# Query buffer ordered by pair of heads, and softmax shifts moved to their rows by one transfer

## The diff under test

`QQ` and its scratch `q_scr` are ordered by pair of heads, with self and context queries side by side, so that a row of one batch entry is one run of 8 KB (it was two of 4 KB). The four shift rows of a half are then one contiguous run of 4 KB each, and the shift tile takes 64 partitions by 128 in the order of that run; one transfer from `shift` to `QQ` replaces the write to `m_scr`, the wait, the read back, and the wait for it. The copy into `shift` waits for that transfer in place of the write to `m_scr`. The maxima are put in the new order, and their transpose works on 32 columns.

```diff
-        q_scr = dram("q_scr", [B, 2, QROWS, NP * T], BF16)
+        q_scr = dram("q_scr", [B, QROWS, NP, 2, T], BF16)
-        m_scr = dram("m_scr", [2 * B, NS, 32, P], BF16)
-        QQ = sb("QQ", [P, RING, 2, NP, T], BF16)
+        QQ = sb("QQ", [P, RING, NP, 2, T], BF16)
-        M = sb("M", [P, P])
-        shift = sb("shift", [32, NS, P], BF16)
+        M = sb("M", [P, 32])
+        shift = sb("shift", [32 * NS, P], BF16)
...
                 for run in QRUNS:
-                    sp.dma_start(QQ[run[0]:run[0] + run[2], bass.ds(b % RING, 1)].rearrange("r o y n t -> r (o y) (n t)"),
-                                 q_scr[bass.ds(b, 1), :, run[1]:run[1] + run[2], :]
-                                 .rearrange("o y r t -> r (o y) t")).then_inc(s_ldq, 16)
+                    sp.dma_start(QQ[run[0]:run[0] + run[2], b % RING].rearrange("r n y t -> r (n y t)"),
+                                 q_scr[b, run[1]:run[1] + run[2]].rearrange("r n y t -> r (n y t)")
+                                 ).then_inc(s_ldq, 16)
             def shifts(hf, b, half):
+
                 sp.wait_ge(s_n2, hf + 1)
-                sp.dma_start(m_scr[bass.ds(hf, 1)].rearrange("o i r q -> r (o i) q"), shift[:]).then_inc(s_mw, 16)
-                sp.wait_ge(s_mw, 16 * (hf + 1))
-                sp.dma_start(QQ[SHIFT:SHIFT + 2 * NS, bass.ds(b % RING, 1), :, 4 * half:4 * half + 4, :]
-                             .rearrange("i o y n t -> i (o y) (n t)"),
-                             m_scr[bass.ds(hf, 1)].rearrange("o i (h y r) q -> (o i h) y (r q)", h=2, y=2)
-                             ).then_inc(s_mr, 16)
-                sp.wait_ge(s_mr, 16 * (hf + 1))
+                sp.dma_start(QQ[SHIFT:SHIFT + 2 * NS, b % RING, 4 * half:4 * half + 4]
+                             .rearrange("r n y t -> r (n y t)"), shift[:]).then_inc(s_mr, 16)
...
             def shift1(hf):
                 act.wait_ge(s_mt, hf + 1)
-                if not isinstance(hf, int) or hf >= 1:
-                    act.wait_ge(s_mw, 16 * hf)
-                act.activation(shift[:, 0, :], pb(7)[0:32, 0:P], ACT.Copy, scale=-1.0).then_inc(s_n1, 1)
+                if hf >= 1:
+                    act.wait_ge(s_mr, 16 * hf)
+                act.activation(shift[0:32], pb(7)[0:32, 0:P], ACT.Copy, scale=-1.0).then_inc(s_n1, 1)
...
-                dve.scalar_tensor_tensor(out=shift[:, 1, :], in0=pb(7)[0:32, 0:P], scalar=-1.0,
-                                         in1=shift[:, 0, :], op0=ALU.mult, op1=ALU.subtract).then_inc(s_n2, 1)
+                dve.scalar_tensor_tensor(out=shift[32:64], in0=pb(7)[0:32, 0:P], scalar=-1.0,
+                                         in1=shift[0:32], op0=ALU.mult, op1=ALU.subtract).then_inc(s_n2, 1)
...
-                pe.transpose(pb(7)[:, 0:P], M[:], ident[:]).then_inc(s_mt, 1)
+                pe.transpose(pb(7)[0:32, 0:P], M[:], ident[:]).then_inc(s_mt, 1)
```

More of the change, by code:

```diff
@@ L257, in build @@
         s_n2 = sem("shift2_done")
-        s_mw = sem("shift_written")
         s_mr = sem("shift_rows_loaded")
@@ L339, in _ @@
             for ty in range(2):
-                sp.dma_start(q_scr[:, ty, SHIFT:QROWS, :].rearrange("b r t -> r b t"),
+                sp.dma_start(q_scr[:, SHIFT:QROWS, 4 * ty:4 * ty + 4].rearrange("b r n y t -> r b (n y t)"),
                              zrows[0:R].unsqueeze(1).to_broadcast([R, B, NP * T])).then_inc(s_init, 16)
@@ L357, in write_pieces @@
                         b = 2 * c + bb
-                        dst = k_scr[b] if j == 1 else q_scr[b, j // 2, 0:SHIFT]
-                        sp.dma_start(dst.rearrange("(i r) (n t) -> (r n) i t", i=3, n=NP),
-                                     piece[c % 2][:, j, :, bb * T:(bb + 1) * T]).then_inc(s_pw[c], 16)
+                        if j == 1:
+                            dst = k_scr[b].rearrange("(i r) (n t) -> (r n) i t", i=3, n=NP)
+                        else:
+                            dst = q_scr[b, 0:SHIFT, :, j // 2, :].rearrange("(i r) n t -> (r n) i t", i=3)
+                        sp.dma_start(dst, piece[c % 2][:, j, :, bb * T:(bb + 1) * T]).then_inc(s_pw[c], 16)
             def load(b):
@@ L469, in qq0 @@
             def qq0(i):
-                return QQ[:, i].rearrange("p y n t -> p (y n t)").bitcast(F32)
+                return QQ[:, i].rearrange("p n y t -> p (n y t)").bitcast(F32)
             def rstd_of(c):
@@ L896, in maxima @@
             def maxima(hf):
-                Mv = M[:, 0:32].rearrange("p (h y n u) -> p y h n u", y=2, h=2, n=4)
+                Mv = M[:].rearrange("p (h n y u) -> p y h n u", y=2, h=2, n=4)
                 dve.wait_ge(s_red, 8 * hf + 8)
@@ L1217, in pass1 @@
                 k2 = K[:, slot, hp].rearrange("p o h t -> p (o h) t")
-                q2 = QQ[:, slot, 0, hp].rearrange("p o t -> p (o t)")
-                qc2 = QQ[:, slot, 1, hp].rearrange("p o t -> p (o t)")
+                q2 = QQ[:, b % RING, hp, 0]
+                qc2 = QQ[:, b % RING, hp, 1]
                 kc2 = Kc[:, bass.ds(hp * B + b, 1)].rearrange("p o h t -> p (o h t)")
@@ L1245, in pass2 @@
                 k2 = K[:, slot, k].rearrange("p o h t -> p (o h) t")
-                q2 = QQ[:, slot, 0, k].rearrange("p o t -> p (o t)")
-                qc2 = QQ[:, slot, 1, k].rearrange("p o t -> p (o t)")
+                q2 = QQ[:, b % RING, k, 0]
+                qc2 = QQ[:, b % RING, k, 1]
                 b0, b1 = pb(2 + 2 * (k % 2)), pb(3 + 2 * (k % 2))
```

## What the kernel has to compute

```python
q = _heads(x @ Wq + bq); k = _heads(x @ Wk + bk); v = _heads(x @ Wv + bv)
att = jnp.where(causal, jnp.einsum('bhqd,bhkd->bhqk', q, k) * scale, -inf)
y = jnp.einsum('bhqk,bhkd->bhqd', softmax(att), v)
qc = _heads(x @ Wcq + bcq)
attc = jnp.einsum('bhqd,bhkd->bhqk', qc, kc) * scale      # kc, vc from the context
y = y + jnp.einsum('bhqk,bhkd->bhqd', softmax(attc), vc)
x = x + tanh(g_xattn) * (y @ Wp + bp)
# ffn: router softmax, argmax expert e, then per token
h = relu(xn @ W1[e] + b1[e]); x = x + tanh(g_ffn) * gate * (h @ W2[e] + b2[e])
```

## Where the time went without the edit

| what | value |
|---|---|
| median of 3 runs | 312.67 us (311.2 to 314.19) |
| profiled execution, its own time | 310.41 us |
| its span | 308.6 us |
| VectorE (DVE) busy | 233.4 us, 76% |
| TensorE (PE) busy | 224.2 us, 73% |
| DVE busy from 150 to 160 us | 9.90 of 10 us |
| share of the chain that ended last: DVE, DMA, PE | 45%, 15%, 15% |
| QQ<-q_scr, 512 KB, issue to landing | 5.1 us |
| m_scr<-shift, 16 KB, issue to landing | 2.5 us |
| xs_scr<-rcd,slot (scatter), issue to landing | 2.8 us |
| DVE z L952 waited for ACT rcd L728 | 2.5 us, once |

### Its profile

One profiled execution on the slowest core, in us unless ns is written; L12 is line 12 of the kernel. 1 busy time (PEld: TensorE's weight loads), 2 busy tenths in 40 slices (PEclk: granted clock), 3 DMA queues, 4 the chain that ended last, 5 costly groups with the idle time before them and its releaser, 6 DMA issues.

```text
span 308.6 us, 6535 instructions
## 1 busy us (share of the span) xinstructions
PE 224.2 (73%) x2047; PEld 158.4 (51%) x2047; DVE 233.4 (76%) x664; ACT 154.4 (50%) x275; POOL 149.9 (49%) x239
## 2 busy tenths in 40 slices
PE   0893634666698999889879888888552049999990
PEld 0461423334365655656546555655231039999980
DVE  2899998998979799899999999753536505766660
ACT  1682504102666555747547546698221028777750
POOL 5389580113524355447645565598546202444542
PEclk9999585957999999999999999999855559999996
DMA  6935699675025060611713410049700631333310
GB/s 178 138 38 153 160 178 337 151 147 158 27 68 114 18 161 6 152 28 39 171 25 94 106 39 2 7 129 335 226 34 34 172 78 54 90 105 93 85 29 10
DMA packets 26753, 32.15 MB, mean 104 GB/s; under 512 B 4657, under 2 KB 20598, under 8 KB 26625
## 3 DMA queue, kind: packets, MB, share of 16 engines
q1 hardware_dynamic: 24640, 28.05, 37.7%
q0 software_dynamic: 1504, 3.17, 3.1%
q10 hardware_dynamic: 576, 0.53, 0.7%
HBM read 20.96 MB, written 11.23 MB: 104 GB/s over the span
## 4 chain that ended last, share of the span: by engine, by line
DVE 45%; DMA 15%; PE 15%; issue 11%; SPq 6%; POOL 5%; DVEq 2%; ACT 0%; POOLq 0%; ACTq 0%
DVE top L893 16%; PE ps_all L1437 3%; DMA K<-kc_scr 3%; DMA probs<-xs_scr 3%; DVE K L799 3%; DMA xs_scr<-rcd,slot 2%; PE ps_all L1446 2%; DMA QQ<-q_scr 2%; DVE w L839 2%; POOL xs_scr L562 2%; DVE xh L822 1%; DMA xs_scr<-zrow 1%; DVE M L907 1%; DMA m_scr<-shift 1%; DVE rec L920 1%
## 5 line engine op out<-in xcount | busy, mean ns | idle before, releaser
L893 DVE TENSOR_REDUCE top<-ps_all 128x8 f32<-128x512 f32 x128 | 81.5, 681 | 8.9 <-PE ps_all L1226 8.7
L662 ACT ACTIVATE probs<-ps_all 128x1024 f32<-128x1024 f32 x64 | 65.4, 1024 | 29.3 <-PE ps_all L1252 28.9
L526 POOL TENSOR_SCALAR_AFFINE_SELECT probs<-probs 128x512 f32<-128x512 f32 x64 | 41.5, 654 | 38.7 <-ACT probs L662 38.7
L1225 PE MATMUL ps_all<-K,QQ 128*128 128x512 bf16 x64 | 26.7, 417 | 22.3 <-DVE top L893 12.8
L608 POOL DMA_INDIRECT out<-probs x23 | 22.6, 983 | 38.8 <-DVE probs L1142 37.2
L1127 DVE TENSOR_TENSOR probs<-ps_all,cols 128x512 f32<-128x512 f32 x23 | 15.9, 692 | 22.5 <-PE ps_all L1437 21.0
L1250 PE MATMUL ps_all<-QQ,K 128*128 128x256 bf16 x128 | 28.6, 277 | 4.1 <-DMA QQ<-m_scr 3.8
L492 POOL TENSOR_TENSOR w<-w 128x512 bf16<-128x512 f32 x12 | 16.6, 1385 | 29.6 <-DVE w L839 29.5
L1437 PE MATMUL ps_all<-probs,K 128*128 128x128 f32 x184 | 26.2, 289 | 0.0
L1251 PE MATMUL ps_all<-QQ,K 128*128 128x128 bf16 x128 | 25.0, 222 | 0.0
L1446 PE MATMUL ps_all<-w,probs 128*128 x184 | 24.2, 276 | 0.2 <-ACT probs L768 0.2
(11 more groups left out here) (189 smaller groups left out, 561.6 us busy)
## 6 DMA issues: line engine op xcount, KB each, us to landing
QQ<-q_scr SPq DMA_DIRECT2D x8, 512.0 KB, 5.1
q_scr<-w SPq DMA_DIRECT2D x16, 192.0 KB, 3.2
probs<-xs_scr SPq DMA_DIRECT2D x23, 129.0 KB, 2.0
QQ<-q_scr SPq DMA_DIRECT2D x8, 256.0 KB, 6.0
w<-in_w SPq DMA_DIRECT2D x1, 2048.0 KB, 9.4
k_scr<-w SPq DMA_DIRECT2D x8, 192.0 KB, 3.3
K<-k_scr SPq DMA_DIRECT2D x8, 192.0 KB, 2.9
x_sb<-in_x SPq DMA_DIRECT2D x4, 256.0 KB, 4.1
```

The costliest lines, as they stand in the source:

```text
L526: pool.affine_select(out=v, in_=v, compare_op=ALU.is_ge, fill=0.0, base=0, pattern=[[0, 4], [1, P]], channel_multiplier=-1).then_inc(s_sel, 1)
L662: act.activation(probs[:, k, :], pb(2 + 2 * (k % 2), 2), ACT.Exp).then_inc(s_exp, 1)
L893: dve.tensor_reduce(top[:, j, 8 * i:8 * i + 8], pb(at[i]).rearrange("p (g k) -> p g k", k=64), AX_X, ALU.max).then_inc(s_red, 1)
L1225: pe.matmul(b0, q2[:, P:T], k2, start=True, stop=True)
```

## Forecast, written ahead of the run

The prediction took VectorE to set the pace in steady attention, with gains only at the stage's two ends: 0.3 + 0.3 + 2.2 = 2.8 us, to 309.9 us, range 306.8 to 313.0.

## Measured

New time over old: 1.0124, so slower.

The changed kernel is slower. Its median over 20 runs is 315.96 us (314.03 to 318.91), that of the kernel before 312.0 us (310.62 to 314.58, 20 runs too); the ratio is 1.0124, with a 95% interval of 1.0101 to 1.0147. The same kernel measured once more, side by side with two variants on one chip, gave 1.013 (1.0075 to 1.0184, 6 runs). The profiled execution of the first set has a span of 314.2 us, that of the second 312.4 us; the kernel before has 308.6 us.

A forecast was written before the change was run, and what follows sets the result against it.

The forecast's parts named there:

- VectorE sets the pace: Steady attention: VectorE busy 9.90 of 10 us, same work in both kernels; taking a leg from 16 round trips gives nothing.
- The gain at the end: End of attention: weights issued about 4 us earlier, VectorE's 2.5 us wait behind the scatter mostly goes; 2.2 us gained.
- the way to the other side: End of attention: earlier weights catch the scatter before, issued from 199 us; the wait moves and grows, to 314.5 us.
- The gain at the start: Start of attention: VectorE waits 1.06 us for ScalarE, which waits for the shift buffer to be read; 0.3 us gained.
- The 8 KB rows: First load: the same bytes move in half as many pieces; 0.3 us gained.

## Afterwards

### Why the prediction was wrong

The forecast was 309.9 us, a gain of 2.8 us, with a range that ended at 313.0; the kernel took 315.96 us against 312.0 before, 1.24% more.

**The main cause** is a thing the prediction called unchanged. It said that VectorE sets the pace (right: 9.90 of 10 us busy) and that its work is the same in both kernels. The instructions and their sizes are the same, but the second shift piece is now written to partitions 32 to 63, while all around it VectorE writes from partition 0 up. Such an instruction no longer overlaps its neighbours: it starts 0.03 us behind the end of the one before (it was 0.08 us ahead of it), and the next one starts 0.31 us after it and not 0.20. That is 0.22 us at a shift that VectorE reaches without idling. From the third to the fifteenth of the 16 shifts (the instructions of VectorE that write the second piece) it came to 2.2 us: 117.3 and 117.4 us with the piece on 32 to 63, 115.1 us three times with it on 0 to 31, in the profiles in which TensorE's clock held.

That is less than twelve times 0.22, and it is not spread evenly. In a profile of the changed kernel with 117.3 us, of the twelve steps from shift to shift four are longer by 0.25 to 0.33 us each, one by 0.57, the first three by 0.4 together, and four by nothing. Behind the twelfth and fourteenth shift the next instruction of VectorE ends 0.97 us after GpSimd's scatter instruction in both kernels, although it starts later in the changed one, and so absorbs the loss; behind the tenth it got through beside the scatter in the kernel before, and was held in the changed one, where it starts later.

With this one thing put into the kernel before, it slowed by 1.1% (ratio 1.011, interval 1.0074 to 1.0146), some 3.4 us; the write of the shifts to scratch, which reads 64 partitions then, changed with it. With the new layout and two direct transfers, the kernel whose piece is on partitions 0 to 31 was 0.9935 of the kernel before, the same one with the piece on 32 to 63 was 1.0042.

The Trainium skill has a rule for this. Its page "VectorE: DVE Perf Modes", section "Two Vector instructions with no wait between them", gives as a model that an instruction whose output starts in another group of 32 partitions than the last output into the same memory is held until every earlier one has finished. By that rule both the shift and its successor are held, and the traces agree: -0.08 to +0.03 us ahead of the shift, 0.20 to 0.31 us behind it.

**The gain at the end** named the right waits and had the balance wrong. The weights did go out earlier against the last shifts, 0.59 us after them and not 4.35 us, and VectorE's wait of 2.50 us behind the later scatter was gone. But the way to the other side that the prediction named, at 314.5 us, happened: the weights met the scatter before it. They went out 0.23 us after the start of that scatter's second half, and ScalarE's copy waited 4.28 us, with the exps of pass 2 behind it. From the last shift to the first block load of the experts the changed kernel took 50.2 us, and 49.8 in a second profile; the kernel before took 48.7. The 2.2 us that the prediction counted as gained here were a loss of 1.1 to 1.5 us. Together with the longer stretch from the third to the fifteenth shift this makes up the difference of the spans: 2.2 and 1.1 us against 3.8 in the second profile, 4.2 and 1.5 us against 5.6 in the first.

With SyncE busy 0.7 us longer (two transfers in place of one) the same stretch took 46.0 and 46.4 us, and VectorE's wait behind the later scatter was 0.8 to 0.9 us. That is 2.3 to 2.7 us less than before, near the 2.2 us that was forecast. How much of it the earlier weights bring is not settled: with the weights as late as before, and only the second piece moved, the stretch took 47.0 and 47.8 us. In ratios the two transfers were worth 0.9 points (1.0042 against 1.013).

**The gain at the start**, 0.3 us for the shift buffer, was not there: VectorE waited 1.03 us and had waited 1.06. A wait for one landing was exchanged for a wait for one landing. TensorE's wait of 3.77 us had been hidden behind VectorE, as the prediction said: it fell to 1.84 us, and the third shift came at 77.7 us as before.

**The 8 KB rows**, 0.3 us, rested on no measured row and gave nothing that shows: the 512 KB load took 5.3 us from issue to landing and had taken 5.1. No run has the rows alone.

So the change with two transfers and the second piece on partitions 0 to 31, where neither the place nor the scatter spoils it, is worth -0.65% (0.9935, 0.99 to 0.9971); in its first comparison the same kernel stood at 0.9965 (0.992 to 1.001). What stays open is the part of TensorE's clock. In the first profile of the changed kernel the stretch from the third to the fifteenth shift was 119.3 us, 2.0 us more than in its second, and it had two drops of the clock where the second had none from 84 us on. Drops came in five of seven profiles with the piece on 32 to 63 and in one of four with it on 0 to 31; whether the new place brings them about was not tested.

### What to carry to other kernels

When a change moves a small tile to other partitions so that a DMA can take it in one piece, ask what the writing engine has before and behind it: on the engine that sets the pace, an output to another group of 32 partitions lost 0.22 us of overlap with its neighbours, and 16 of them cost 1.1% of the kernel, more than the 0.65% that the rest of the change brought. Do not multiply the loss by the count, though: a later wait can absorb it or make it larger. Compare start plus duration with the next start; a lost overlap is in no wait and in no duration. And a bulk load that may go earlier needs a look at the small transfers it will meet: 0.7 us of delay was worth 0.9 points.

### What the runs showed of the hardware

At the shifts that VectorE reaches without idling, consecutive instructions with outputs from partition 0 overlap by 0.08 us at their borders, and the overlap is lost on both sides of a 32-partition instruction that writes partitions 32 to 63.

VectorE's `work` (128x16, two inputs) behind the tenth, twelfth and fourteenth shift, beside the second half of a scatter by GpSimd, ended 0.96 to 0.98 us after GpSimd's instruction in 28 of 33 cases over the eleven profiles, although it started anywhere from 0.56 to 1.03 us after the start of that instruction. The other five ended sooner; four of them had started 0.34 to 0.51 us after it. Behind the sixteenth shift, beside the first half, it took 0.15 to 0.18 us.

TensorE's granted clock fell inside the attention stage in the first profile of the changed kernel, where the kernel before kept it. The windows of that profile (window, its length, PE, PEld, DVE, ACT and POOL busy, then granted clock, DMA share, GB/s):

```profile
80.00:84.00 4.00, 1.98 (x16) 0.98 (x14) 3.93 (x10) 1.49 (x2) 2.04 (x3) 0.94 0.02 4
84.00:88.00 4.00, 3.95 (x33) 2.11 (x32) 2.07 (x5) 1.77 (x5) 0.63 (x1) 0.63 0.02 6
156.00:160.00 4.00, 2.70 (x23) 1.81 (x23) 4.00 (x9) 2.77 (x4) 1.17 (x2) 1.00 0.02 4
160.00:164.00 4.00, 3.37 (x25) 2.01 (x28) 3.86 (x14) 1.09 (x2) 1.80 (x3) 0.75 0.02 4
164.00:168.00 4.00, 3.95 (x52) 2.23 (x50) 3.67 (x7) 1.98 (x6) 3.48 (x6) 0.82 0.21 72
```

and of the kernel before:

```profile
80.00:84.00 4.00, 2.53 (x18) 1.29 (x18) 3.93 (x9) 2.07 (x3) 2.60 (x4) 1.00 0.14 41
84.00:88.00 4.00, 3.92 (x58) 2.52 (x59) 2.78 (x6) 1.75 (x5) 1.27 (x2) 1.00 0.05 12
160.00:164.00 4.00, 3.98 (x58) 2.60 (x59) 3.97 (x7) 2.12 (x7) 3.69 (x6) 1.00 0.22 72
```

The lower level, 1.2 of 2.4 GHz, came after TensorE had idled part of the time, waiting for VectorE (1.98 us busy of 4 where the first drop begins, 2.70 us of 4 from 156 to 160 us, ahead of the second), and VectorE then had to wait for TensorE (2.07 us busy of 4). The drops do not belong to the changed kernel as such: its second profile (ratio 1.013) and one with later weights (ratio 1.0075) had none between 84 and 204 us, and one of the kernel with the piece back on partitions 0 to 31 had one near 140 us (ratio 0.9935).
